# Logits and transposed masks of the sparse layers in the accumulation banks, and three lists of steps set anew

## The diff under test

The logits go to the first ACC bank and the transposed masks to the second ACC bank; both are idle until the first down-projection. The matmuls of hidden piece 1 become a step of their own, `m1c`, which can stand ahead of the masks as `m0c` does, and `m1` keeps only the closing matmul. The output gate of the linear attention gets one wait more in its first use, for the last `f0.end`. The list of the opening, which was generated in part from rules, is written out, and the lists of the opening, the loop round and the close have new orders.

```diff
 def hidden(s, k="f"):
-    return [f"{k}{s}.m0c", f"{k}{s}.mk", f"{k}{s}.m0", *(...), f"{k}{s}.d7",
+    return [f"{k}{s}.m0c", f"{k}{s}.mk", f"{k}{s}.m1c", f"{k}{s}.m0", *(...), f"{k}{s}.d7",
             f"{k}{s}.end"]
...
@@ VectorE, choose @@
-            out = ps[:, RING[s] + 1, 0:NT * 2 * NE].rearrange("p (t e) -> p t e", t=NT)
+            out = ps[:, ACC[s], 0:NT * 2 * NE].rearrange("p (t e) -> p t e", t=NT)
@@ ScalarE, mask_out @@
-            a.activation(maskT[s][0:NE, :], ps[0:NE, RING[s] + 1, :], ACT.Copy).then_inc(F[s]["mtb"], 1)
+            a.activation(maskT[s][0:NE, :], ps[0:NE, ACC[s] + 1, :], ACT.Copy).then_inc(F[s]["mtb"], 1)
@@ TensorE, router @@
-                    last = t_.matmul(ps[:, RING[s] + 1, at:at + (NE if k else 2 * NE)],
+                    last = t_.matmul(ps[:, ACC[s], at:at + (NE if k else 2 * NE)],
@@ TensorE, masks and ffn @@
-                last = t_.transpose(ps[0:NE, RING[s] + 1, t * P:(t + 1) * P], mask[s][:, t, :], ident[:, :])
+                last = t_.transpose(ps[0:NE, ACC[s] + 1, t * P:(t + 1) * P], mask[s][:, t, :], ident[:, :])
...
         def ffn(i, s, m):
-            if m == 1:
-                eng.wait_ge(F[s]["mtb"], i + 1)
+            bank = RING[s] + m % 2
             if m >= 2:
                 eng.wait_ge(F[s]["hl"], NM * i + m - 1)
-            bank = RING[s] + m % 2
-            if m:
                 channels(bank, w1, m, s, close=False)
             else:
                 eng.wait_ge(F[s]["mtb"], i + 1)
@@ TensorE, gate_rows @@
+            if isinstance(i, int) and i == 0:
+                eng.wait_ge(proj[0]["x2"], FIRST)
@@ TensorE, parts @@
-            parts[f"f{s}.m0c"] = lambda i, s=s: channels(RING[s], w1, 0, s, close=False)
+            for m in range(2):
+                parts[f"f{s}.m{m}c"] = lambda i, s=s, m=m: channels(RING[s] + m, w1, m, s, close=False)
...
@@ the loop round, from the sparse layer on (before, then after) @@
-        "z.o4", "z.o5", "g.end", "z.o6", "z.o7", "f1.ln", "z.o8", "f1.T", "og", "f1.rt", "f1.lg", "f1.m0c", "f1.mk",
-        "rec0", "f1.m0", "rec1", "f1.m1", "f1.d0", "rec2", "f1.m2", "f1.d1", "rec3", "f1.m3", "f1.d2", "rec4",
-        "f1.m4", "rec5", "f1.d3", "f1.m5", "rec6", "f1.d4", "f1.m6", "o.rms", "f1.d5", "f1.m7", "f1.d6", "f1.d7",
-        "f1.end"]
+          "g.d7", "z.o4", "z.o5", "g.end", "z.o6", "z.o7", "f1.ln", "z.o8", "f1.T", "og", "f1.rt", "f1.lg",
+          "f1.m0c", "f1.m1c", "f1.mk", "rec0", "f1.m0", "f1.m1", "rec1", "f1.d0", "rec2", "f1.m2", "rec3",
+          "f1.d1", "f1.m3", "f1.d2", "rec4", "f1.m4", "rec5", "f1.d3", "f1.m5", "rec6", "f1.d4", "f1.m6",
+          "f1.d5", "o.rms", "f1.m7", "f1.d6", "f1.d7", "f1.end"]
```

More of the change, by code:

```diff
@@ L1014, in hidden @@
 def hidden(s, k="f"):
-    return [f"{k}{s}.m0c", f"{k}{s}.mk", f"{k}{s}.m0", *(f"{k}{s}.{p}{m - (p == 'd')}" for m in range(1, 8) for p in "md"), f"{k}{s}.d7",
+    return [f"{k}{s}.m0c", f"{k}{s}.mk", f"{k}{s}.m1c", f"{k}{s}.m0", *(f"{k}{s}.{p}{m - (p == 'd')}" for m in range(1, 8) for p in "md"), f"{k}{s}.d7",
             f"{k}{s}.end"]
@@ L1033, with counted @@
 W_STREAM.insert(W_STREAM.index("g.u1") + 1, "o.x")
[L1036 to L1048, removed]
[14 rows of a table removed]
[L1068 to L1079, removed]
[6 rows of a table removed]
-CLOSE = ["g.T", "rec7", "g.m0", "g.u0", "g.m1", "g.u1", "g.d0", "g.m2", "g.u2", "g.d1", "g.m3", "g.u3",
-        "o.mean", "g.d2", "o.ln", "g.m4", "g.u4", "g.d3", "g.m5", "g.u5", "o.T", "g.d4", "g.m6", "g.u6", "g.d5",
-        "g.m7", "o.x", "z.y", "g.u7", "g.d6", "o.wo", "g.d7", "g.end", "e.rms", "f1.ln", "e.gT", "f1.T", "e.x",
[6 rows of a table removed]
+START = ["p0.mask", "init0", "p0.T", "init1", "p1.mask", "p0.wo", "p0.x", "f0.ln", "f0.T", "f0.rt", "f0.lg",
[31 rows of a table added]
+def counted(names):
+    seen = {}
+    for name in names:
+        seen[name] = seen.get(name, -1) + 1
+        yield name, seen[name]
+BEFORE = list(counted(START))
+MERGED = ["g.T", "rec7", "g.m0", "g.u0", "o.x", "g.m1", "g.u1", "o.mean", "z.y", "g.d0", "o.ln", "g.m2", "g.u2",
[6 rows of a table added]
+CLOSE = ["g.T", "rec7", "g.m0", "g.u0", "g.m1", "g.u1", "g.d0", "g.m2", "g.u2", "g.d1", "g.m3", "g.u3",
+         "o.mean", "g.d2", "o.ln", "g.m4", "g.u4", "g.d3", "g.m5", "o.T", "g.u5", "g.d4", "g.m6", "g.u6",
+         "g.d5", "g.m7", "o.x", "g.u7", "z.y", "o.wo", "e.rms", "g.d6", "g.d7", "g.end", "e.gT", "e.x", "f1.ln",
[7 rows of a table added]
 Z_NEXT = Z_START[1:] + steps("z.o", NOUT) + ["og"] + steps("rec", T8)[:CUT]
```

## The computation

```python
x = L0_attn_a_x                                             # (8, 512, 256), f32
x = x + _L0_attn_a_ref(_layernorm(x, axis=-1), ...)         # 16 heads, the softmax of the top 307 query rows
x = x + _L0_ffn_ref(_layernorm(x, axis=-1), ...)            # sparse layer, below
x = x + _L0_attn_b_ref(_layernorm(x, axis=-1), ...)         # gated linear attention over the batch axis, then gated FFN
x = x + _L0_ffn_ref(_layernorm(x, axis=-1), ...)            # the same sparse layer again

def _L0_ffn_ref(x, router_w, router_b, w1, b1, w2, b2):     # 256 -> 1024 -> 256, 16 blocks of 64, the best 4 kept
    prob = jax.nn.softmax(xf @ router_w.T + router_b, axis=-1)
    _, idx = jax.lax.top_k(prob, TOPK)
    mask = jnp.zeros((n, NBLK), bool).at[jnp.arange(n)[:, None], idx].set(True)
    h = jnp.einsum('nd,ibd->nib', xf, w1b) + b1b
    h = jax.nn.relu(jnp.where(mask[:, :, None], h, 0.0))
    y = jnp.einsum('nib,dib->nd', jnp.where(mask[:, :, None], h, 0.0), w2b) + b2
    return y.reshape(x_shape)

def _gla(x, ...):                                           # q, k, v, alpha from projections of xb
    def step(S, qkva):
        q_t, k_t, v_t, a_t = qkva
        S = a_t[..., None] * S + k_t[..., :, None] * v_t[..., None, :]
        o_t = jnp.einsum('bhk,bhkv->bhv', q_t, S)
        return (S, o_t)
    ...
    return o * _silu(xb @ wog.T + bog) @ wo.T, S_final
```

## Where the time went without the edit

| what | value |
|---|---|
| median of 3 runs | 1641.37 us (1632.99 to 1645.67) |
| time of the profiled execution | 1636.81 us |
| its span | 1635.1 us |
| TensorE matmuls busy | 1466.7 us, 90% |
| VectorE busy | 1112.2 us, 68% |
| ScalarE busy | 664.5 us, 41% |
| GpSimd busy | 550.5 us, 34% |
| mean granted TensorE clock | 0.975 |

### Profiler output for the unedited kernel

How to read it: one execution, slowest core, us unless ns; L and a number is a source line. 1 busy time by engine, 2 the same in 40 slices (tenths; PEclk the granted TensorE clock), 3 DMA queues, 4 the chain that set the end, 5 groups by cost and what they waited for, 6 DMA issues and landing times.

```text
span 1635.1 us, 25241 instructions
## 1 busy us (share of the span) xinstructions
PE 1466.7 (90%) x8675; PEld 1043.5 (64%) x8724; DVE 1112.2 (68%) x2180; ACT 664.5 (41%) x924; POOL 550.5 (34%) x697
## 2 busy tenths in 40 slices
PE   4788999999898569999988899999999999999898
PEld 2333443443343158888877587878778787878787
DVE  4787888888877955555557767667585857757443
ACT  1366666666666412322233333334333233432221
POOL 6244634535632013513311322332223233222420
PEclk9999999999999869999999999999999999999899
DMA  5222323223222030011100000101010010100001
GB/s 163 43 51 64 68 49 69 65 51 70 52 51 55 1 132 26 27 52 39 33 28 14 21 19 1 39 1 38 0 38 0 13 26 0 38 0 14 13 1 26
DMA packets 56413, 61.03 MB, mean 37 GB/s; under 512 B 15733, under 2 KB 41637, under 8 KB 56349
## 3 DMA queue, kind: packets, MB, share of 16 engines
q1 hardware_dynamic: 42653, 43.89, 10.3%
q0 software_dynamic: 13408, 16.29, 4.7%
q10 hardware_dynamic: 288, 0.00, 0.0%
HBM read 25.51 MB, written 8.90 MB: 21 GB/s over the span
## 4 chain that ended last, share of the span: by engine, by line
PE 44%; issue 25%; DVE 13%; POOL 9%; ACT 5%; DMA 1%; SPq 0%; DVEq 0%; POOLq 0%; ACTq 0%; another core or an unknown queue 0%
PE ps L1838 12%; PE ps L1866 10%; DVE mc L521 4%; PE ps L845 4%; PE ps L818 3%; POOL h L1443 3%; PE ps L832 3%; PE ps L1849 3%; POOL kT L1416 2%; PE ps L787 2%; PE ps L775 2%; ACT pT0a L704 1%; PE ps L1824 1%; PE ps L1878 1%; DVE race L629 1%
## 5 line engine op out<-in xcount | busy, mean ns | idle before, releaser
L521 DVE TENSOR_REDUCE mc<-ps 128x2 f32<-128x1024 f32 x256 | 306.3, 1220 | 41.7 <-PE ps L818 41.1
L1866 PE MATMUL ps<-w_hi,h 128*128 128x256 f32 x1024 | 221.9, 300 | 0.2 <-DVE h L1678 0.2
L1745 ACT ACTIVATE h<-ps 128x512 fp32r<-128x512 f32 x128 | 76.5, 598 | 329.5 <-PE ps L1899 199.0
L267 POOL DMA_DIRECT2D k_st<-k_hi x256 | 123.5, 488 | 243.9 <-PE ps L832 227.5
L1838 PE MATMUL ps<-xT_b,w_hi 128*128 128x512 f32 x512 | 170.2, 413 | 4.3 <-ACT maskT L1739 4.3
L1866 PEld LDWEIGHTS ps<-w_hi,h 128*128 128x128 f32 x1024 | 166.9, 190 | 5.1 <-DVE h L1678 3.3
L818 PE MATMUL ps<-k_st,q_st 48*128 48x512 f32 x512 | 133.8, 522 | 38.5 <-DVE mc L521 31.8
L1678 DVE SCALAR_TENSOR_TENSOR h<-ps,h 128x512 fp32r<-128x512 f32 x128 | 88.4, 690 | 113.7 <-ACT h L1745 112.2
L1443 POOL TENSOR_TENSOR h<-hf,h 128x512 fp32r<-128x512 f32 x56 | 72.4, 1293 | 252.4 <-DVE h L1691 252.4
L818 PEld LDWEIGHTS ps<-k_st,q_st 48*128 48x128 f32 x512 | 50.3, 194 | 166.4 <-DVE mc L521 92.6
L1866 PE MATMUL ps<-w_lo,h 128*128 128x256 f32 x512 | 143.3, 280 | 0.0
(11 more groups left out here) (266 smaller groups left out, 3347.7 us busy)
## 6 DMA issues: line engine op xcount, KB each, us to landing
q_st<-q_hi SPq DMA_DIRECT2D x256, 32.0 KB, 2.2
k_st<-k_hi POOLq DMA_DIRECT2D x256, 32.0 KB, 1.9
q_st<-q_lo SPq DMA_DIRECT2D x128, 32.0 KB, 2.0
k_st<-k_lo POOLq DMA_DIRECT2D x128, 32.0 KB, 2.0
x<-in_x_dram SPq DMA_DIRECT2D x8, 512.0 KB, 3.8
x_dram<-x SPq DMA_DIRECT2D x8, 512.0 KB, 2.9
yn<-x_dram SPq DMA_DIRECT2D x16, 256.0 KB, 4.5
x<-x_dram SPq DMA_DIRECT2D x16, 256.0 KB, 3.8
```

The source lines that it names most:

```text
L267: eng.dma_start((q_st, k_st)[which][par][64 * e + DH * r:64 * e + DH * r + DH, j, :].bitcast(F32), src[(2 * j + e) * DH:(2 * j + e + 1) * ...
L521: v.tensor_reduce(mc[par][:, qt, 2 * HU + j:MC:NPAIR], ps[:, at:at + 2, :], AX_X, ALU.max).then_inc(max_done, 1)
L1745: a.activation(h[s][m % 2][0][:, :], ps[:, RING[s] + m % 2, :], ACT.Relu).then_inc(F[s]["relu"], 1)
L1866: last = t_.matmul(ps[:, ACC[s] + t // 2, (t % 2) * D:(t % 2 + 1) * D], h[s][m % 2][a][:, t * P:(t + 1) * P], ws[k][:, m, :], start=m == 0 ...
```

## A guess before measuring

The prediction took the kernel as bound by TensorE from 620 us on. Savings of 5 us in the loop, 4 us in the opening and 2 us in the close sum to 11 us, 0.7%, giving 1631 us, between 1617 and 1641 us.

## On the chip

The kernel needs nearly the same time, 0.43% less.

| what | before | after |
|---|---|---|
| median | 1639.68 us (13 runs, 1632.99 to 1649.29) | 1633.19 us (13 runs, 1630.17 to 1635.27) |
| ratio | | 0.9957, interval 0.9942 to 0.9973 |
| span of the profiled execution | 1635.1 us | 1628.8 us |

The ratio says 7 us gained, with 4 to 10 us in its interval. The page's first part, after: TensorE's busy time is 1465.2 us against 1466.7 us, so 4.8 of the 6.3 us between the two spans are idle time of TensorE.

The account below looks back on a forecast made before the run.

Parts of the forecast that it names:

- That TensorE bounds the stage: From 620 us on, TensorE was taken as the limit, busy 90.06 of 93.86 us in a loop round.
- That only idle time can change: No matmul is added or removed, so only TensorE's idle time, about 3.8 us a loop round, can be given back.
- the mask's wait of 1.3 us: Sparse layer, each loop round: TensorE's 1.3 us wait for VectorE's mask mostly goes with piece 1's six matmuls ahead.
- part is given back at the first down-projection: Each loop round: 0.8 us of new wait for the ReLU and low part, against 1.8 us saved.
- The saving of 1 us a round, 5 us in all: Five loop rounds: 1.8 us of waits saved less 0.8 us of new wait in each.
- the wait for the mask's copy: Sparse layer, each loop round: TensorE's 0.5 us wait for the copied mask was to mostly go.
- The waits of 0.7 us for the layer norm and the RMS: Loop round: these two waits of TensorE, 0.7 us each, were to stay.
- a new order of the opening would hide a fifth of the recurrence's and norms' waits, 4 us: Opening: these waits sum to more than 20 us, of which reordering can hide perhaps a fifth, 4 us.
- These copy waits: Opening: the masks' waits, 0.9 us and 4.3 us, were called small; no saving was named for them.
- 2 us of 12.7 us idle: Close, from 1479 us to the end: 2 us of TensorE's 12.7 us idle time was to be gained.
- within 1%, the likeliest case given: Whole kernel: a time within 1% of before, chance 0.62; faster by over 1% had 0.31, slower 0.07.
- The way to the other side: Recurrence steps on VectorE ahead of low parts add 2 us a round, opening saves nothing: 1650 us; slower by over 1%, 0.07.

## Afterwards

### Why the kernel got 0.4% faster, and where the prediction was right and wrong

**The main cause** is the new place of the six matmuls of hidden piece 1, which now fill a wait of TensorE instead of following it. In the five loop rounds they run while VectorE makes the mask, and a wait of 1.3 us goes; in seven of the nine sparse layers of the opening they stand behind the mask transposes and cover ScalarE's copy of the masks. With these matmuls moved alone, all other steps in their old order, the kernel took 1630.76 us, ratio 0.9945 (0.9922 to 0.9969) to before; the whole change has 1633.19 us and 0.9957 (0.9942 to 0.9973). With the banks alone it was 0.9992 (0.9974 to 1.001), with the new orders but without the move 1.0016 (0.9996 to 1.0035). The banks are only the permission: before, the masks stood in the bank that piece 1 needs. In the traces the move alone takes 2.2 us out of the five rounds and 4.1 us out of the opening.

**That TensorE bounds the stage** was right. A round went from 93.86 us, 90.06 busy, to 93.28 us, 90.18 busy. That only idle time can change was right for these rounds, all at a granted clock of 1.00, but not in general: with the new orders and without the move the same matmuls kept TensorE 91.73 us busy in a round with a clock of 0.98, against 90.13 us in one with 1.00, and with the six matmuls moved alone the opening had 1.0 us less busy time.

**That the mask's wait of 1.3 us would go** was right. It went with the whole change and with the six matmuls moved alone. With the matmuls placed in the loop just behind the mask transposes the wait stayed at 1.3 us and the round was 94.32 us, against 93.42 us ahead of them.

**That part is given back at the first down-projection** was right, and its size too: 0.8 us forecast, 0.8 us measured. Before, the six matmuls stood between piece 0's closing matmul and the down-projection, and the ReLU (598 ns) and the low part (690 ns) ran under them.

**The saving of 1 us a round, 5 us in all, was too large.** The measured gain is 0.58 us a round, 2.9 us, of which the move makes 0.44 us. The mis-sized term is the wait for the mask's copy. The prediction had it mostly go from 0.5 us. It did not get shorter at all, since between the mask transposes and the first closing matmul, which needs the copy, TensorE still has only one step of the recurrence. The row of 0.5 us before was also read too long. It holds a closing matmul whose weight load is in the trace and whose own record is not (of the eight closing matmuls of a round five have a record before, all eight after):

```profile
1176.64 0.60 PE L1886 MATMUL ps<-ident,mask 128*16 128x128 f32 x4 [1.34 <-DVE mask L1562]
...
1177.92 0.10 PEld L1899 LDWEIGHTS ps<-maskT,expand 128*128 128x128 bf16 x1 [0.42 <-ACT maskT L1739]
...
1178.15 0.67 PE L1936 MATMUL ps<-tok,head_sum 128*128 128x128 f32 x4 [0.51 <-ACT maskT L1739]
1178.35 0.60 ACT L1745 ACTIVATE h<-ps 128x512 fp32r<-128x512 f32 x1 [0.48 <-remote]
```

After, with the record there:

```profile
1173.05 0.60 PE L1888 MATMUL ps<-ident,mask 128*16 128x128 f32 x4
...
1174.34 0.60 PE L1898 MATMUL ps<-maskT,expand 128*128 128x512 bf16 x2 [0.29 <-ACT maskT L1741]
...
1174.76 1.08 ACT L1747 ACTIVATE h<-ps 128x512 fp32r<-128x512 f32 x2 [0.48 <-PE ps L1898]
```

Before, the recurrence step ahead ends at 1177.64 us and the weights of the closing matmul load at 1177.92 us; from the mask transposes to the first ReLU it is 1.71 us in both. So the wait for the copy was 0.3 us before and after, and there was never 0.5 us to save. TensorE was also 0.1 to 0.2 us longer busy in a round. The rest of the 0.58 us, 0.14 us, came with the new order of the loop. The waits of 0.7 us for the layer norm and the RMS were forecast to stay; one did and one made way for another, told below.

**That a new order of the opening would hide a fifth of the recurrence's and norms' waits, 4 us,** is the step that failed in its reason. The recurrence's waits in the opening were 6.8 + 3.4 = 10.2 us and are 5.5 + 5.0 = 10.5 us. The opening gained 1.5 us. With only the six matmuls moved it gained 4.1 us: the waits of TensorE for the mask's copy, 4.3 us in six places, and 0.9 us for a mask were gone, with 3.5 us of waits for the low parts in their place, and 1.0 us was busy time. These copy waits were set aside as small. By the traces the move pays 3.5 to 5.5 us in the opening in the old order (431.4 and 431.1 us without it, 425.9 to 427.5 us with it) and 3.0 us in the new one (432.8 and 429.8 us). The new order gives nothing back; with the move it was 2.3 to 3.9 us longer than the old, in one trace against three. One new wait is in plain sight, in the waits of TensorE of the opening after the change:

```profile
PE ps L1937 <- DVE tok L1607: 5.5, 5, 1.7
...
PE ps L1937 <- DVE pr L1607: 5.0, 5, 1.6
PE ps L1840 <- POOL w_g L1380: 3.1, 1, 3.1
```

The projections come earlier in the new order than GpSimd's low part of the gate weight, and TensorE stands for 3.1 us. Of the 2.3 to 3.9 us between the openings 1.5 to 2.3 us are idle time of TensorE, and the rest is busy time by the records (396.2 us against 394.6 to 395.7 us), with the granted clock lower at other places in each trace. Which part of the idle time is this wait was not tested by itself. The timed runs don't show a cost of the new opening: with the old opening and the new loop and close the ratio was 0.9959 (0.9936 to 0.9982).

**The close** was put at 2 us of 12.7 us idle (counted to 1636 us; to the end of the span at 1635.1 us it is 11.8 us). The traces give 0.5 us, which is not shown to be a gain: TensorE's idle time there is 12.0 us after, and with the same close behind another opening the close took 158.0 us instead of 155.3 us. The biggest wait is for the norm of the last block: 3.1 us before, 3.5 us after.

**In the loop the other reordering mostly moved a wait.** The layer norm's square root was moved ahead of a SiLU in ScalarE's order. The wait of TensorE's transposes for the norm, 0.7 us, went, and 0.8 us for the SiLU came, because the switch from square root to SiLU now stands right ahead of it. In all the round is 0.14 us shorter than with the six matmuls moved alone (93.28 against 93.42 us). The timeline of ScalarE and TensorE after:

```profile
1123.79 1.28 ACT L1769 ACT_TABLE_LOAD   x1
...
1125.08 0.60 ACT L1769 ACTIVATE hf<-ps 128x512 f32<-128x512 f32 x1
...
1125.73 0.73 PE L1840 MATMUL ps<-xT_b,w_gate_b_hi 128*128 128x512 f32 x2 [0.81 <-ACT hf L1769]
```

The load takes 1.28 us. The Trainium skill, "ScalarE: Activation LUTs", section "What ACT_TABLE_LOAD costs", gives about 1283 ns for it, and the trace agrees; the drain of about 1380 ns that it adds to each switch is not seen in this row, where the load starts 0.02 us after ScalarE's last instruction and the SiLU 0.01 us after the load ends; here the trace decides.

**The total**: 1631 us forecast, 1633.19 us measured, inside 1617 to 1641 us, and within 1%, the likeliest case given. That it came so near is in part luck: the sum was too large in each of its three terms, and the median of before, from which it was taken off, was 1641.37 us in three runs and 1639.68 us in thirteen. The way to the other side, VectorE's recurrence ahead of the low parts at 2 us a round, did not come: the round got shorter. The sum was 11 us, the ratio says 7 us, and the traces' stage says 4.9 us.

### What to carry to other kernels

When an engine waits for a small result that another makes, look at which independent work stands directly behind the wait and what keeps it there; here it was only a shared bank. Moving it in front pays the wait less what it was covering at its old place: 1.3 us saved, 0.8 us of new wait and 0.1 to 0.2 us of busy time given back. And where a wait is short, look whether a matmul without a record stands in it. An order that was written for one position of such a block should not be judged without it: the new lists were 0.4% faster than before with the move and no faster without it.

### What the runs showed that I had not expected

**The granted clock fell in a stage that is over 95% busy, after a wait of 1.3 us.** In the new order without the move, TensorE waited 1.3 to 1.4 us for the mask and 0.3 us for its copy in every round looked at. In the first round the granted clock stayed 1.00 and the round took 93.92 us; in the next two, with the same program and the same two waits, the granted clock over the 4.8 us from the mask's transposes on was 0.65 (in the second), TensorE ran part of it at the lower of its two levels, 1.2 GHz, and the rounds took 95.45 and 95.31 us. Against the 93.28 us of the whole change, leaving the wait open cost 0.6 us where the clock held and 2.0 to 2.2 us where it didn't. The kernel before has the same wait of 1.34 us and a clock of 1.00 in its rounds; why one order dips and the other doesn't is open, and so is whether the wait is what makes it fall. The Trainium skill, "TensorE: Matmul & The Clock Gate", Part 1, says that the gate passes either half or all of the pulses by how busy TensorE has been, and that the same kernel can meet it in different phases from run to run. The rows here agree on two levels, and they show a difference between rounds of one execution; what sets it no run here shows.

**The unchanged part moves as much as the change.** The first transposes of the changed stage start at 577.3 us in one profile and at 583.5 us in another, with the same program ahead of them. And the same opening took 425.9, 427.3 and 427.5 us in three traces, the same close 155.3 and 158.0 us in two, with the clock falling at other places. Counted from a fixed mark, the rounds, which have an even clock, repeat to within 0.04 us (93.41, 93.44, 93.42 and 93.40 us in the kernel with the matmuls moved), so 0.1 us a round can be read from one trace, where ten to thirteen runs left an interval of 5 to 8 us on the whole time.
